# Graph layer: edges ordered by quarter of their destination, and edge pairs that share a step with node units

## What was changed

The edges are now ordered by quarter of their destination node (12500 nodes each), and by relation inside a quarter; the whole order is computed ahead of the first pair (`columns`, `turn`, `piece`), not in four blocks. There are again 200 pairs, 50 to a quarter. Pairs are summed and scattered one at a time instead of in quads: three 128x128 blocks of the 0/1 matrix per pair instead of ten per two pairs, and a pair's scatters wait for those of the pair before. Node units have 500 nodes, 100 units in all. For the first 58 steps only pairs run. From step 58 on each step holds one pair and one half of a unit (three of its six gate chunks), so two pairs share two steps with one unit, the unit being of a quarter whose scatters have landed; from step 200 on only unit halves are left, to step 258 and the drain behind it. From step 54 on the pair's stages use one PSUM bank each instead of two, and the units use two banks for the chunks, one for the two inner layers and one for the last. `agg` is zeroed with three transfers in flight instead of two, all ahead of the steps.

```diff
-BLOCKS = 4
 ROWS = 125
-COLS = EDGES // BLOCKS // ROWS
+COLS = EDGES // ROWS
+GROUP = 100
+COL_GROUPS = COLS // GROUP
 PAIR = 2 * P
-BLOCK_PAIRS = (ROWS * COLS + 2 * (PAIR - 1)) // PAIR
-BLOCK_TILES = 2 * BLOCK_PAIRS
-BLOCK_SLOTS = BLOCK_PAIRS * PAIR
-PAIRS = BLOCKS * BLOCK_PAIRS
+QUARTERS = 4
+QROWS = NODES // QUARTERS
+CLASSES = NUM_REL * QUARTERS
+PAIRS = -(-(EDGES + QUARTERS * (PAIR - 1)) // (2 * PAIR)) * 2
 TILES = 2 * PAIRS
-QUAD = 4
-QUADS = TILES // QUAD
-SAME_BLOCKS = QUAD * (QUAD + 1) // 2
+SAME_BLOCKS = 3
...
-UNIT = 512
-UT = UNIT // P
-UNITS = -(-NODES // UNIT)
+ZERO_FLIGHT = 3
+UNIT = 500
+UT = 4
+UR = UNIT // UT
+UNITS = NODES // UNIT
+QUARTER_UNITS = UNITS // QUARTERS
+QUARTER_PAIRS = PAIRS // QUARTERS
...
+NB = QUARTER_PAIRS + 4
+N0 = NB + 4
...
-        B_T, B_P, B_H, B_M, B_G = (bank[0], bank[1], bank[2:4], bank[4:6], bank[6:8])
+        B_T, B_H, B_M, B_G = (bank[0:2], bank[2:4], bank[4:6], bank[6:8])
-        N_X1, N_C, N_X2, N_Y = (bank[1], bank[2:5], bank[5], bank[6:8])
+        N_C, N_X, N_Y = (bank[1:4:2], bank[5], bank[7])
-        EDGE_RUN = dict(loops=((16, 32), (40, 56), (56, 80), (88, 104), (104, 128), (136, PAIRS - 16)), unroll=8)
-        NODE_RUN = dict(loops=((4, UNITS - 6),), unroll=4)
+        RUN = dict(loops=((16, 40), (72, 184), (216, 248)), unroll=8)
+        LAST = N0 + 2 * UNITS + 10
...
+                if not at.odd:
+                    k = at.unit + 2
+                    if k.within(UNITS):
+                        row = first_row(mybir.EngineType.SP, k)
+
+                        sp.wait_ge(scattered, 32 * min(QUARTER_PAIRS + 2 * k.n, PAIRS) if isinstance(k.n, int)
+                                   else 32 * PAIRS if at.about >= PAIRS else (QUARTER_PAIRS + 2 * k.n) * 32)
+
+                        sp.sem_inc(units_cleared, 1)
+                        wait_from(sp, row_ready, k.n - 1)
+                        sp.sem_inc(units_cleared, 1)
+                        sp.dma_start(agg_in[0:UR, k.slot(2), :, :],
+                                     unit_view(agg, row)).then_inc(agg_loaded[k.slot(2)], 16)
...
-                if not at.odd:
-                    return
-                for k in (at + 7, at + 8):
-                    if k.within(PAIRS):
-                        pool.wait_ge(src_loaded[k.slot(8)], 16 * (k.turn(8) + 1))
-                        wait_from(pool, normed, k.n - 7)
-                        pool.sem_inc(gathers_cleared, 1)
-                        for t in range(2):
-                            nc.gpsimd.indirect_dma_start(
-                                out=xg[:, k.slot(8), t, :], out_offset=None, in_=x[:, :],
-                                in_offset=bass.IndirectOffsetOnAxis(ap=src_ring[:, k.slot(8), t:t + 1], axis=0)
-                            ).then_inc(gathered[k.slot(8)], 16)
                 k = at - 4
                 if k.within(PAIRS):
-                    g = k.quad
                     pool.wait_ge(idx_ready, k.n + 1)
-                    if isinstance(k.n, int) and g.n == 0:
-                        for i in range(2):
-                            pool.wait_ge(agg_zeroed[i], 8 * ZERO_DMAS)
-                    pool.wait_ge(summed_ready, (g.n + 1) * 2)
-                    wait_from(pool, scattered, g.n * 16 * QUAD)
+                    if isinstance(k.n, int) and k.n == 0:
+                        for i in range(ZERO_FLIGHT):
+                            pool.wait_ge(agg_zeroed[i], 16 * (ZERO_DMAS // ZERO_FLIGHT))
+                    pool.wait_ge(summed_ready, k.n + 1)
+                    wait_from(pool, scattered, k.n * 32)
                     pool.sem_inc(scatters_cleared, 1)
-                    for t in range(QUAD):
-                        e = k - 1 + t // 2
+                    for t in range(2):
                         nc.gpsimd.indirect_dma_start(
                             out=agg[:, :],
-                            out_offset=bass.IndirectOffsetOnAxis(ap=scatter_idx[:, e.slot(8), t % 2:t % 2 + 1], axis=0),
-                            in_=summed[:, g.slot(4), t, :], in_offset=None, compute_op=ALU.add).then_inc(scattered, 16)
-            run_steps(pool, -8, last=PAIRS + 5, step=step, **EDGE_RUN)
-            def node_step(at):
-                k = at - 2
-                if k.within(UNITS):
+                            out_offset=bass.IndirectOffsetOnAxis(ap=scatter_idx[:, k.slot(8), t:t + 1], axis=0),
+                            in_=summed[:, k.slot(4), t, :], in_offset=None, compute_op=ALU.add).then_inc(scattered, 16)
+                k = at + 8
+                if k.within(PAIRS):
+                    pool.wait_ge(src_loaded[k.slot(8)], 16 * (k.turn(8) + 1))
+                    wait_from(pool, normed, k.n - 7)
+                    pool.sem_inc(gathers_cleared, 1)
+                    for t in range(2):
+                        nc.gpsimd.indirect_dma_start(
+                            out=xg[:, k.slot(8), t, :], out_offset=None, in_=x[:, :],
+                            in_offset=bass.IndirectOffsetOnAxis(ap=src_ring[:, k.slot(8), t:t + 1], axis=0)
+                        ).then_inc(gathered[k.slot(8)], 16)
+                k = at.unit - 3
+                if at.odd and k.within(UNITS):
+                    row = first_row(mybir.EngineType.Pool, k)
                     pool.wait_ge(y_ready, k.n + 1)
-                    nc.gpsimd.dma_start(out=y[:, k.slot(Y_SLOTS), :, :], in_=unit_view(x, k.n),
+                    nc.gpsimd.dma_start(out=y[0:UR, k.slot(Y_SLOTS), :, :],
+                                        in_=unit_view(x, row),
                                         accum_op=ALU.add).then_inc(x_added[k.slot(Y_SLOTS)], 16)
-            run_steps(pool, 2, last=UNITS + 2, step=node_step, **NODE_RUN)
+            run_steps(pool, -8, last=LAST, step=step, **RUN)
...
+            def columns(n):
+                i, b = n // BATCHES, n % BATCHES
+                pe.wait_ge(win_ready, i + 1)
+                pe.wait_ge(lane_ready, n + 1)
+                wait_from(pe, cols_out, n - 2)
+                for c in range(BATCH):
+                    last = nc.tensor.matmul(E_COLS[n % 3][:, c * WV:(c + 1) * WV], hot_lane[:, n % HOT_SLOTS, :, c],
+                                            win_parts[:, i % 2, :, :, b * BATCH + c].rearrange("p n w -> p (n w)"),
+                                            start=True, stop=True)
+                last.then_inc(cols_done, 1)
+            def turn(i, g):
+                pe.wait_ge(cols_out, (i + 1) * BATCHES)
+                wait_from(pe, turn_out, i * TURNS + g - 1)
+                for w in range(4):
+                    last = nc.tensor.matmul(E_TURN[g % 2][0:GROUP, w * P:(w + 1) * P], col_parts[:, i % 2, g * 4 + w, :],
+                                            ident16[:, :], start=True, stop=True)
+                last.then_inc(turn_done, 1)
...
+            def piece(i, b, at_tile):
+                if b == 0:
+                    pe.wait_ge(turn_out, (i + 1) * TURNS)
+                    pe.wait_ge(tile_ready, i + 1)
+                for w in range(b * WINDOWS // BATCHES, (b + 1) * WINDOWS // BATCHES):
+                    for n in range(PARTS):
+                        last = nc.tensor.matmul(E_PLACE[n][:, bass.ds(at_tile[w // 2], SPAN)],
+                                                turned_parts[:, i % 2, n * WINDOWS + w, :], hot_tile[:, i % 2, w, :],
+                                                start=False, stop=False)
+                last.then_inc(piece_done, 1)
...
-                    for to in range(QUAD):
-                        ps = B_G[to // 2][:, (to % 2) * D:(to % 2 + 1) * D]
-                        todo = []
-                        for t in range(to, QUAD):
-                            e = k - 1 + t // 2
-                            todo += [(same[:, g.slot(2), same_span(t).start + to, :], m[:, e.slot(4), (t % 2) * D:(t % 2 + 1) * D])
-                                     for m in (m_hi, m_lo)]
-                        for i, (lhs, rhs) in enumerate(todo):
-                            last = nc.tensor.matmul(ps, lhs, rhs, start=i == 0, stop=i == len(todo) - 1)
-                    last.then_inc(sum_done, 1)
...
+            def sums(k):
+                if not k.within(PAIRS):
+                    return
+                pe.wait_ge(m_ready, k.n + 1)
+                pe.wait_ge(same_ready, k.n + 1)
+                wait_from(pe, summed_ready, k.n if k.both else k.n - 1)
+                for to in range(2):
+                    ps = B_G[k.bank][:, to * D:(to + 1) * D]
+                    todo = []
+                    for t in range(to, 2):
+                        todo += [(same[:, k.slot(2), same_span(t).start + to, :], m[:, k.slot(4), t * D:(t + 1) * D])
+                                 for m in (m_hi, m_lo)]
+                    for i, (lhs, rhs) in enumerate(todo):
+                        last = nc.tensor.matmul(ps, lhs, rhs, start=i == 0, stop=i == len(todo) - 1)
+                last.then_inc(sum_done, 1)
...
+            def edge_step(at):
```

(276 more changed lines are left out.)

1000 lines of the change are left out of this document (495 added, 505 removed).

## What the kernel has to compute

```python
h = relu(layernorm(x))                      # 50000 x 256
S = h[src]                                  # gather, one row per edge
for r in range(2):                          # relation of the edge
    msgs = where(rel == r, relu(relu(S @ W_rel[r].T + b_rel[r]) @ W_rel[r].T + b_rel[r]), msgs)
agg = segment_sum(msgs, dst)                # scatter-add, 50000 x 256
i, f, g, o = split(agg @ W_ih.T + b_ih + b_hh, 4)
c = sigmoid(i) * tanh(g)
hn = sigmoid(o) * tanh(c)
y = relu(relu(hn @ W1.T + b1) @ W2.T + b2) @ W3.T + b3
out = x + y
```

## The kernel as it stood

| what | value |
|---|---|
| time, median of 3 runs (range) | 2547.19 us (2545.97 to 2548.07) |
| profiled execution: its own time, its span | 2547.57 us, 2545.9 us |
| busy: PE, DVE, ACT, POOL | 87%, 73%, 65%, 44% |
| mean granted clock of TensorE | 0.961 |
| chain that ended last, by engine | PE 57%, POOL 17%, issue 14%, DMA 6%, ACT 4% |

### One profiled run, no edit

One profiled execution on the slowest core, in us unless ns is written; L12 is line 12 of the kernel. 1 busy time (PEld: TensorE's weight loads), 2 busy tenths in 40 slices (PEclk: granted clock), 3 DMA queues, 4 the chain that ended last, 5 costly groups with the idle time before them and its releaser, 6 DMA issues.

```text
span 2545.9 us, 50650 instructions
## 1 busy us (share of the span) xinstructions
PE 2210.1 (87%) x14435; PEld 1442.0 (57%) x14436; DVE 1850.8 (73%) x4659; ACT 1655.5 (65%) x3695; POOL 1128.8 (44%) x909
## 2 busy tenths in 40 slices
PE   5478897888978888777787399999999999999997
PEld 2356686666866667666666154555555554555553
DVE  7367776777767777666665288888888888888886
ACT  5457786778767777666665266666666666666664
POOL 0438888888888888888887200000000000000000
PEclk9789999999999999999999699999999999999998
DMA  9975565555665656555665478888888888888876
GB/s 355 373 254 99 103 108 101 102 101 99 108 103 101 98 101 109 103 101 100 104 106 79 92 161 191 190 193 188 190 190 193 190 187 190 191 194 187 190 192 149
DMA packets 382327, 392.62 MB, mean 154 GB/s; under 512 B 259333, under 2 KB 312853, under 8 KB 376087
## 3 DMA queue, kind: packets, MB, share of 16 engines
q0 software_dynamic: 90912, 156.30, 36.6%
q1 hardware_dynamic: 288803, 234.97, 33.0%
q10 hardware_dynamic: 2516, 0.14, 0.1%
HBM read 183.79 MB, written 155.92 MB: 133 GB/s over the span
## 4 chain that ended last, share of the span: by engine, by line
PE 57%; POOL 17%; issue 14%; DMA 6%; ACT 4%; DVE 1%; SPq 0%; POOLq 0%; ACTq 0%; DVEq 0%
PE bank L1170 30%; POOL agg L589 11%; POOL xg L571 6%; PE bank L1182 5%; PE bank L1200 5%; PE bank L1138 3%; PE bank L1105 3%; PE bank L1042 3%; DMA agg<-zeros 3%; PE bank L1190 2%; PE bank L1121 2%; PE bank L1089 2%; ACT hot_tile L626 2%; ACT xn L676 2%; DMA agg<-summed,scatter_idx 1%
## 5 line engine op out<-in xcount | busy, mean ns | idle before, releaser
L1170 PE MATMUL bank<-a_hi,ihT 128*128 128x512 f16 x2352 | 701.7, 380 | 44.6 <-DMA a_lo<-row_lo 44.6
L589 POOL DMA_INDIRECT agg<-summed,scatter_idx x400 | 648.6, 1621 | 175.4 <-issue 153.9
L600 POOL DMA_DIRECT2D y<-in_x x98 | 84.0, 857 | 1023.1 <-DVE y L975 980.5
L571 POOL DMA_INDIRECT xg<-in_x,src_ring x400 | 394.9, 987 | 208.8 <-issue 119.1
L1170 PE MATMUL bank<-a_lo,ihT 128*128 128x512 f16 x1176 | 446.7, 380 | 0.0
L1170 PEld LDWEIGHTS bank<-a_hi,ihT 128*128 128x128 f16 x2352 | 230.5, 98 | 323.5 <-issue 47.3
L1138 PE MATMUL bank<-m_hi,same 128*128 128x256 f16 x1000 | 248.9, 291 | 106.7 <-DVE m_lo L868 106.6
L1121 PE MATMUL bank<-relT,h_hi 128*128 x1600 | 317.9, 273 | 0.0
L659 ACT ACTIVATE count_tmp<-same_before 128x128 f16<-128x128 f16 (+3 forms) x400 | 183.9, 466 | 185.3 <-DVE same_before L931 185.1
L925 DVE BATCH_NORM_STATS2 stats<-xg 128x6 f32<-128x256 f32 x400 | 149.6, 416 | 210.0 <-DMA xg<-in_x,src_ring 210.0
L1105 PE MATMUL bank<-s_hi,relT 128*128 128x256 f16 x1600 | 292.1, 278 | 0.0
(11 more groups left out here) (138 smaller groups left out, 4885.9 us busy)
## 6 DMA issues: line engine op xcount, KB each, us to landing
agg<-zeros SPq DMA_DIRECT2D x24, 2112.0 KB, 10.8
agg_in<-agg SPq DMA_DIRECT2D x98, 512.0 KB, 4.6
y<-in_x POOLq DMA_DIRECT2D x98, 512.0 KB, 8.1
out<-y SPq DMA_DIRECT2D x98, 512.0 KB, 7.9
dst_ring<-dst_rows SPq DMA_DIRECT2D x100, 256.0 KB
xg<-in_x,src_ring POOLq DMA_INDIRECT x400
agg<-summed,scatter_idx POOLq DMA_INDIRECT x400
src_ring<-src_slot SPq DMA_DIRECT2D x200, 1.0 KB, 2.6
```

The costliest lines, as they stand in the source:

```text
L571: nc.gpsimd.indirect_dma_start(out=xg[:, k.slot(8), t, :], out_offset=None, in_=x[:, :], in_offset=bass.IndirectOffsetOnAxis(ap=src_ring[: ...
L589: nc.gpsimd.indirect_dma_start(out=agg[:, :], out_offset=bass.IndirectOffsetOnAxis(ap=scatter_idx[:, e.slot(8), t % 2:t % 2 + 1], axis=0), ...
L1170: last = nc.tensor.matmul(N_C[c % 3][:, :], lhs, rhs, start=i == 0, stop=i == len(todo) - 1)
```

## Timing with the edit

The edit cost 15.8% of the run time.

The changed kernel takes 2947.18 us (median; 2942.68 to 2956.14) against 2546.5 us: a ratio of 1.158, 95% interval 1.156 to 1.159. The profiled execution has a span of 2948.2 us.

A forecast was written before the change was run, and what follows sets the result against it. GpSimd bounded the edge stage and TensorE the node stage; overlapped, TensorE bounds shared steps. First scatter 175, pairs alone 443, shared steps 1491, units left 313 and end 35 sum to 2457 us; predicted 2455, range 2385 to 2560.

The forecast's parts named there:

- up to the first scatter: Start of the kernel: first scatter, at 161.63 us before, comes at about 175 us with the whole order ahead of it.
- 54 pairs alone: Edge pairs running before any unit: 54 at 8.2 us each give 443 us.
- 142 shared steps: Steps holding a pair and half a unit: 142 at 10.5 us each give 1491 us.
- units left, and the end: After the shared steps: 29 units at 10.8 us give 313 us, and the end takes 35 us.
- the smaller unit: Node units: 500 of 512 columns, so half a unit takes TensorE 5.4 us.
- The pair alone: Edge stage: waiting for the scatter before, a pair running alone takes 8.2 us, against 6.45 us.
- The rival named ahead: Shared steps: x-into-y accumulation shares GpSimd's queue, landing 6 us or more, step 11.5 us, total 2600 us; slower given 0.19.
- TensorE as the floor: Shared steps: TensorE's 4.64 us per pair and 5.4 us per half unit set at least 10.1 us; 10.5 taken.

## Afterwards

### Why the prediction was wrong

**The main cause.** A unit of 500 nodes puts 125 partitions, instead of 128, into its load from `agg` and its store to `out`, and such a transfer runs on 5 of the 16 DMA engines: a load raises its semaphore 6 times as it lands instead of 16, and its 4 KB packets run five at a time instead of 16. Splitting those two transfers into 112 and 13 partitions, with nothing else touched, takes the changed kernel from 2947 to 2495 us, from 15.8% slower than the kernel before to 2.0% faster; giving the kernel before transfers of 125 and 3 partitions takes it from 2545 to 3015 us.

**By what it slows the kernel.** The five crowded engines hold up whatever needs all sixteen. The turn of a unit (its transposition by DMA) goes out in packets of 256 bytes. In the steps that hold a pair and half a unit (shared steps), these packets took 86 ns in the mean, 28 ns with the split, though the median is 18 ns in both: a few of them took up to 9.5 us. Where only units run, it is this turn that sets the pace: a unit takes 14.9 us instead of 11.0, and with the split 11.9. In the shared steps the scatter is late too. That of nearly every second pair (67 of 142), in whose step a unit's load and store go out, lands 11.7 us after the start of its last issue, where the others take 3.8; GpSimd waits for it before the next scatter, and the gather behind that comes late for VectorE. Without scatters the shared step fell from 13.5 to 10.8 us though the turns still landed after 11.2 us; with scatters and with the split it was 11.0 us. In the shared steps it takes both, the crowded engines and scatters that cannot wait for them.

**The sum, term by term**, in us; the stages are cut at the first scatter, the issue of the turn of the first unit's low half, and that of unit 71's (counted from 0):

| stage | forecast | changed | with the split |
|---|---|---|---|
| up to the first scatter | 175 | 172.6 | 172.3 |
| 54 pairs alone | 443 (8.2 each) | 364.8 (6.8) | 369.1 (6.8) |
| 142 shared steps | 1491 (10.5 each) | 1919.8 (13.5) | 1567.3 (11.0) |
| units left, and the end | 348 | 491.0 | 390.1 |
| span | 2457 | 2948.2 | 2498.8 |

**The step that failed.** The forecast counted the smaller unit only as fewer columns for TensorE (500 of 512) and let the transfers of a unit cost what they did with 128 partitions: what 125 partitions do to them was put at nothing, without a reason. By what the split gives back, that one omission is 352 us in the shared steps and 101 us in the units alone.

**The pair alone was over-priced by a misreading.** The forecast put it at 8.2 us: two scatters of about 1.55 us with their gaps, a landing of 3.75 us after the last issue, and 0.74 us more. But the 3.75 us count from the start of that issue, which the timeline of GpSimd in the kernel before has at the same time:

```profile
1418.05 1.54 POOL L589 DMA_INDIRECT agg<-summed,scatter_idx  x1 [0.31 <-issue]
```

So the sum has the last scatter twice. Read rightly it gives 6.3 us, less than the 6.45 us that GpSimd's instructions took per pair before; a pair alone took 6.8 us. That is 1.85 us too much for each of 54 pairs, 100 us in all; the stage came out 78 us under the forecast.

**Where the forecast was close, it was so partly by luck.** With the split the kernel lands within 2% of the 2455 us that were predicted. But there the pairs alone were 74 us cheaper than forecast, the shared steps 76 us and the rest 42 us dearer. With the pair alone read rightly the forecast would have stood near 2357 us.

**The rival named ahead was the right symptom with the wrong cause.** It had the scatter's landing grow to 6 us or more because the accumulation of `x` into `y` shares its queue, and a step of 11.5 us. Every second landing grew to 11.7 us, and the step to 13.5 us; but with the split the landing was 3.9 us with that accumulation still in the same queue.

**TensorE as the floor held.** The forecast had a shared step at 10.1 us at least by TensorE's work (its terms add up to 10.0), and took 10.5; with the split it was 11.0, with TensorE 91% busy. In the changed kernel TensorE also pays for its waits in clock. Its timeline behind one of them:

```profile
1540.70 0.99 PE L1475 MATMUL bank<-a_hi,ihT 128*128 128x500 f16 x2 [4.63 <-DMA a_lo<-row_lo]
1541.49 0.62 PE L1475 MATMUL bank<-a_lo,ihT 128*128 128x500 f16 x1
1541.91 0.62 PE L1475 MATMUL bank<-a_hi,ihT 128*128 128x500 f16 x1
```

After 4.63 us of idling a matmul of 500 columns starts 0.42 us after the one before, which is the 1.2 GHz level; the granted clock is 0.90 between 1500 and 1600 us, and 0.97 there with the split.

### What to carry to other kernels

When a tile size changes, look at what the new number of partitions does to each DMA, not only at the columns it saves: 125 partitions instead of 128 cost 469 us in the kernel before, and two transfers of 112 and 13 gave 452 us back in the changed one. A high DMA busy share with few GB/s, and longer waits for transfers that were not touched, were the signs of a few crowded engines here. When a wait shows up in a trace (here scatter for scatter), ask whether the wait is new or the thing waited for has become slow: only the second explains this result.

### What was not expected of the hardware

- The issue of a DMA turn behind the slow transfers on its queue took 5.66 us in the median where it took 1.24 us before, and SyncE could do nothing else meanwhile. Between 1500 and 2000 us it ended 1.5 us after the load ahead of it had landed and 4.3 us before the store had (medians). Moved ahead of them it was issued in 1.26 us.
- In the shared steps the mean busy share of the DMA engines was 0.90 while they moved 122 GB/s, and with the split 0.81 at 149 GB/s. The share counts slow packets as busy: about as many 256-byte packets (143727 and 143368) took 12.3 ms of the 16 engines' time, summed, and 4.0 ms with the split.
- Three partitions of 128 decided it: the 4 KB packets of 125 partitions ran five at a time, those of 112 and 13 up to 19.
